# SiLU as one ScalarE activation, and layer 1's experts four slots apart

**Profile.** How to read it: one execution, slowest core, us unless ns; L and a number is a source line. 1 busy time by engine, 2 the same in 40 slices (tenths; PEclk the granted TensorE clock), 3 DMA queues, 4 the chain that set the end, 5 groups by cost and what they waited for, 6 DMA issues and landing times.

```text
span 1175.8 us, 27731 instructions
## 1 busy us (share of the span) xinstructions
PE 870.2 (74%) x11832; PEld 553.7 (47%) x11832; DVE 745.4 (63%) x1373; ACT 582.1 (50%) x942; POOL 427.4 (36%) x259
## 2 busy tenths in 40 slices
PE   4988986587687898559677889657768777544776
PEld 2566773244346675325334677424433667322333
DVE  6767776667546776567753777656752578673641
ACT  3216773643354776443254577364335478371254
POOL 5103663044320747022522365304341077502420
PEclk8988997789898999779899899778989889576899
DMA  7901110097023111059104111009702221009000
GB/s 275 253 1 38 54 42 20 1 293 235 3 57 78 52 57 38 1 183 314 34 2 109 48 49 56 20 0 274 246 2 56 65 83 58 20 26 312 22 2 10
DMA packets 52411, 102.60 MB, mean 87 GB/s; under 512 B 6216, under 2 KB 40152, under 8 KB 48424
## 3 DMA queue, kind: packets, MB, share of 16 engines
q1 hardware_dynamic: 52288, 100.83, 28.5%
HBM read 70.95 MB, written 29.87 MB: 86 GB/s over the span
## 4 chain that ended last, share of the span: by engine, by line
PE 44%; DVE 24%; ACT 14%; issue 7%; DMA 6%; POOL 4%; SPq 1%; DVEq 0%; ACTq 0%; POOLq 0%
PE PS L645 5%; PE PS L665 5%; DVE R L1511 4%; PE PS L650 4%; POOL RG L532 4%; PE PS L732 3%; PE PS L827 3%; PE PS L812 3%; PE PS L894 3%; ACT RG L1252 3%; PE PS L817 2%; PE PS L725 2%; DMA QR<-d_e 2%; DVE FB L1351 2%; PE PS L878 2%
## 5 line engine op out<-in xcount | busy, mean ns | idle before, releaser
L532 POOL TENSOR_TENSOR RG<-RG,MB 128x1024 f32<-128x1024 f32 x96 | 227.0, 2394 | 159.5 <-DMA MB<-d_m 159.5
L1511 DVE TRANSPOSE_TENSOR_REDUCE R<-RG 128x32 f32<-128x1024 f32 x128 | 158.0, 1239 | 85.2 <-ACT RG L1149 83.2
L1149 ACT ACTIVATE RG<-PS 128x512 f32<-128x512 f32 x256 | 146.1, 600 | 103.3 <-PE PS L732 79.0
L1663 DVE TENSOR_REDUCE M<-PS 128x1 f32<-128x512 f32 (+3 forms) x176 | 107.0, 638 | 72.9 <-PE PS L847 71.7
L1107 ACT ACTIVATE RG<-RG 128x1024 f32<-128x1024 f32 x128 | 134.2, 1060 | 19.8 <-POOL RG L532 19.4
L1252 ACT ACTIVATE RG<-PS 128x384 f32<-128x384 f32 (+1 forms) x192 | 89.4, 543 | 46.7 <-PE PS L880 46.2
L767 PE MATMUL PS<-RG,VP 128*32 128x64 f32 x4096 | 89.2, 231 | 30.4 <-ACT RG L1107 28.3
L725 PE MATMUL PS<-QBD,KS 128*128 128x64 bf16 x2048 | 101.6, 199 | 13.4 <-DMA QR<-d_e 12.1
L732 PE MATMUL PS<-QR,ET 128*128 128x32 bf16 x2560 | 105.2, 194 | 0.0
L725 PEld LDWEIGHTS PS<-QBD,KS 128*128 128x128 bf16 x2048 | 87.4, 102 | 37.0 <-issue 28.7
L845 PE MATMUL PS<-KS,QR 128*128 128x128 bf16 (+3 forms) x256 | 65.6, 312 | 46.5 <-DVE M L1663 33.9
(11 more groups left out here) (246 smaller groups left out, 1600.8 us busy)
## 6 DMA issues: line engine op xcount, KB each, us to landing
MB<-d_m SPq DMA_DIRECT2D x32, 512.0 KB, 3.7
MB<-d_w SPq DMA_DIRECT2D x16, 512.0 KB, 4.4
RG<-d_w SPq DMA_DIRECT2D x16, 512.0 KB, 12.4
d_c<-RG SPq DMA_DIRECT2D x28, 256.0 KB, 4.5
KS<-d_k SPq DMA_DIRECT2D x16, 384.0 KB, 5.6
QR<-d_e SPq DMA_DIRECT2D x8, 768.0 KB, 8.3
KS<-d_c SPq DMA_DIRECT2D x8, 768.0 KB, 8.8
QR<-d_c SPq DMA_DIRECT2D x8, 768.0 KB, 9.5
```

Of the source, the lines that this page charges most:

```text
L532: nc.gpsimd.tensor_tensor(tile, tile, MB[:, u % 2, :], ALU.subtract).then_inc(sub_pool, 1)
L1149: A(tile[:, :, g * NQ:(g + 1) * NQ], bank(B_S + n % NSB).rearrange("p (h q) -> p h q", h=H), ACT.Copy).then_inc(sc_copied, 1)
L1511: V.tensor_reduce(R1[:, kb, :], tile.rearrange("p (a c) -> p a c", c=32), AX.X, ALU.max, apply_transpose=True).then_inc(red_done, 1)
L1663: V.tensor_reduce(M1[:, :].rearrange("p (h t) -> p h t", t=T)[:, h0:h0 + heads, tile], bank(bank1(i), heads * width).rearrange("p (a k) -> ...
```

**Timings so far.**

| | before |
|---|---|
| median of 3 runs | 1168.62 us (1167.42 to 1178.18) |
| the profiled execution | 1177.62 us, span 1175.8 us, mean granted TensorE clock 0.884 |
| PE busy | 870.2 us, 74% |
| DVE busy | 745.4 us, 63% |
| ACT busy | 582.1 us, 50% |
| POOL busy | 427.4 us, 36% |
| chain that ended last, by engine | PE 44%, DVE 24%, ACT 14%, issue 7%, DMA 6%, POOL 4% |

**Computes.**

```python
def swiglu(x, w1, w2, w3):                      # layer 0, shared and 8 experts, hidden 256
    h = x @ w1
    return h * sigmoid(h) * (x @ w2) @ w3
...
    # layer 1: 8 experts, top 2, hidden 128
    for e in range(E):
        mask = (idx == e).astype(x.dtype)
        h = silu(einsum('tkd,hd->tkh', xs, w1[e]) + b1[e])
        x2 = einsum('tkh,dh->tkd', h, w2[e]) + b2[e]
        x3 = einsum('tkd,hd->tkh', xs, w3[e]) + b3[e]
        y = y + sum(x2 * x3 * mask[:, :, None], axis=1)
    z = silu(xt @ sw1.T) * (xt @ sw2.T) @ sw3.T
    return y + z
...
x = hidden_states                               # (4, 512, 128) f32
xn = layernorm(x)
x = x + L0_attn(xn) * silu(L0_ffn(xn))          # 16 heads, relative positions, softmax
xn = layernorm(x)
x = x + L1_attn(xn) * silu(L1_ffn(xn))          # causal, softmax
```

**Patch.**

`silu_at_once` is true for batch 0's feed-forward steps and for the tail steps of the others: there ACT takes Silu in one activation, into two buffers in turn, and DVE only multiplies by the second product. The steps inside layer 0's loop keep the tanh. The SiLU of the feed-forward sum is one activation in place. Layer 1's second shared step and its experts take Silu too (the experts with their bias, straight into one of two buffers), and an expert starts every fourth slot, from 0 to 28, with its output four slots later. The exponential of the linear-attention features (`exp_of_sigma`) moves behind the first exponentials of layer 1, and in batch 0 the routing exponential moves ahead of the feed-forward.

```diff
+def silu_at_once(c, s):
+
+    return c == 0 or s >= TAIL_STEPS
...
-EXPERT_AT = {e: (a, a + 1, a + 2, a + 6, a + 6) for e, a in enumerate((0, 6, 11, 17, 22, 28, 33, 39))}
+EXPERT_AT = {e: (a, a + 1, a + 4, a + 4) for e, a in enumerate(range(0, 32, 4))}
...
-        QMIN = region(3 * S, S)
+        QMIN = region(23 * S, S)
...
-        HE = HH[:, 0, 1, :]
+        HE = (HH[:, 0, 1, :], AA[:, :])
...
-                    pool.wait_ge(qexp_ready, due(qexp_ready, c))
-                    pool.wait_ge(qmax_ready, due(qmax_ready, c))
-                    nc.gpsimd.tensor_tensor(SG, QMAX, QMIN, ALU.add).then_inc(sg_ready, 1)
+
+            def sigma(c):
+                pool.wait_ge(qexp_ready, due(qexp_ready, c))
+                pool.wait_ge(qmax_ready, due(qmax_ready, c))
+                nc.gpsimd.tensor_tensor(SG, QMAX, QMIN, ALU.add).then_inc(sg_ready, 1)
...
                 added(E - 1)
                 if not last:
-                    pool.wait_ge(y_add, due(y_add, b))
+                    sigma(b + 1)
+                    pool.wait_ge(sg_ready, due(sg_ready, b + 1))
...
-                mm(bank(B_H), w("tw1", e * HID, HID), XS[:, e % 2, :], start=True, stop=True)
+                mm(bank(B_H), w("tw1", e * HID, HID), XS[:, e % 2, :], start=True, stop=True).then_inc(eh_ps, 1)
...
-                mm(bank(B_O), w("tw2", e * D, D), HE, start=True, stop=True).then_inc(fo1_ps, 1)
+                mm(bank(B_O), w("tw2", e * D, D), HE[e % 2], start=True, stop=True).then_inc(fo1_ps, 1)
...
-            def ffn_tanh(c, s):
+            def ffn_act(c, s):
                 act.wait_ge(hu_ps, due(hu_ps, c, s + 1))
-                if s:
-                    act.wait_ge(hh_ready, due(hh_ready, c, s))
-                elif c:
-                    act.wait_ge(ga_ready, due(ga_ready, c - 1))
-                A(TH0, bank(ffn_banks(c, s)[0]), ACT.Tanh, scale=0.5).then_inc(th_ready, 1)
-
-            def silu_tanh(c):
+                if silu_at_once(c, s):
+                    if c and s == TAIL_STEPS:
+                        act.wait_ge(hh_ready, due(hh_ready, c, s))
+                    elif s >= 2:
+                        act.wait_ge(hh_ready, due(hh_ready, c, s - 1))
+                    A((TH0, AA0)[s % 2], bank(ffn_banks(c, s)[0]), ACT.Silu).then_inc(th_ready, 1)
+                else:
+                    act.wait_ge(hh_ready, due(hh_ready, c, s) if s else due(hh_ready, c - 1))
+                    A(TH0, bank(ffn_banks(c, s)[0]), ACT.Tanh, scale=0.5).then_inc(th_ready, 1)
+
+            def silu_of_sum(c):
 
                 act.wait_ge(fo_used, due(fo_used, c))
-                A(TH0, GA[:, c % 2, :, :].rearrange("p t d -> p (t d)"), ACT.Tanh, scale=0.5).then_inc(ga_tanh, 1)
+                acc = GA[:, c % 2, :, :].rearrange("p t d -> p (t d)")
+                A(acc, acc, ACT.Silu).then_inc(ga_ready, 1)
...
-                    act.wait_ge(qmin_ready, due(qmin_ready, c))
-                    A(QMIN, QMIN, ACT.Exp).then_inc(qexp_ready, 1)
...
+            def exp_of_sigma(c):
+                act.wait_ge(qmin_ready, due(qmin_ready, c))
+                A(QMIN, QMIN, ACT.Exp).then_inc(qexp_ready, 1)
...
+            exp_of_sigma(0)
+            route_exp(0)
             for s in range(FFN_STEPS):
-                ffn_tanh(0, s)
-                if s == 2:
-                    route_exp(0)
-            silu_tanh(0)
+                ffn_act(0, s)
+            silu_of_sum(0)
...
-                def tanh1(s):
+                def shared1(s):
                     act.wait_ge(hu1_ps, due(hu1_ps, b, s + 1))
                     if s:
                         act.wait_ge(h1_r, due(h1_r, b, s))
                     elif b:
                         act.wait_ge(y1_r, due(y1_r, b - 1))
-                    A(TH[:, :], bank(B_H), ACT.Tanh, scale=0.5).then_inc(th1_r, 1)
+                    if s:
+                        A(TH[:, :], bank(B_H), ACT.Silu).then_inc(th1_r, 1)
+                    else:
+                        A(TH[:, :], bank(B_H), ACT.Tanh, scale=0.5).then_inc(th1_r, 1)
 
                 def expert_act(e):
 
-                    act.wait_ge(hu1_ps, due(hu1_ps, b, 3 + e))
+                    act.wait_ge(eh_ps, due(eh_ps, b, e + 1))
                     if e == 0:
                         act.wait_ge(h1_r, due(h1_r, b))
-                    else:
-                        act.wait_ge(sig1_r, due(sig1_r, b, e))
-                    A(TH[:, :], bank(B_H), ACT.Tanh, scale=0.5, bias=hb1[:, e:e + 1]).then_inc(th1_r, 1)
-                    act.wait_ge(th1_r, due(th1_r, b, 3 + e))
-                    if e:
-                        act.wait_ge(he_r, due(he_r, b, e))
-                    A(AA[:, :], TH[:, :], ACT.Identity, scale=0.5, bias=halfc).then_inc(sig1_r, 1)
+                        act.wait_ge(fo1_ps, due(fo1_ps, b, 1))
+                    elif e >= 2:
+                        act.wait_ge(fo1_ps, due(fo1_ps, b, e))
+                    A(HE[e % 2], bank(B_H), ACT.Silu, bias=w("b1", e, 1)).then_inc(he_r, 1)
+                    act.wait_ge(hu1_ps, due(hu1_ps, b, 3 + e))
                     if e >= 2:
                         act.wait_ge(y_c, due(y_c, b, e - 1))
-                    elif e == 0:
-                        act.wait_ge(fo1_ps, due(fo1_ps, b, 1))
                     A(C3[e % 2], bank(B_U), ACT.Identity, bias=w("b3", e, 1)).then_inc(c3_r, 1)
...
-                tanh1(1)
...
+                shared1(1)
...
-                        act.wait_ge(sg_ready, due(sg_ready, b + 1))
+                        act.wait_ge(qmin_ready, due(qmin_ready, b + 1))
+                        act.wait_ge(qmax_ready, due(qmax_ready, b + 1))
...
                         exp1(HEAD_AT[i])
+                        if HEAD_AT[i] == 0 and more:
+                            exp_of_sigma(b + 1)
...
-                link(V.tensor_scalar(w1[:, :], e2[:, :], 1.0, 2.0, ALU.add, ALU.mult))
+                link(V.tensor_scalar(w1[:, :], e2[:, :], 1.0, 2.0 if c else 1.0, ALU.add, ALU.mult))
...
+                if c:
+                    direct = W8[:, :, TAIL_STEPS // 2 - 1:E]
+                    link(V.tensor_scalar(direct, direct, 2.0, None, ALU.mult))
...
-                link(V.scalar_tensor_tensor(out=AA0, in0=TH0, scalar=1.0, in1=bank(ffn_banks(c, s)[0]), op0=ALU.add, op1=ALU.mult))
+                if silu_at_once(c, s):
+                    act_of_h = (TH0, AA0)[s % 2]
+                else:
+                    act_of_h = AA0
+                    link(V.scalar_tensor_tensor(out=AA0, in0=TH0, scalar=1.0, in1=bank(ffn_banks(c, s)[0]), op0=ALU.add, op1=ALU.mult))
                 if e >= 2:
                     dve.wait_ge(fo_ps, due(fo_ps, c, e - 1))
-                V.tensor_tensor(HH0[:, e % 2, fi, :], AA0, bank(ffn_banks(c, s)[1]), ALU.mult).then_inc(hh_ready, 1)
+                V.tensor_tensor(HH0[:, e % 2, fi, :], act_of_h, bank(ffn_banks(c, s)[1]), ALU.mult).then_inc(hh_ready, 1)
...
-            def silu(c):
-                acc = GA[:, c % 2, :, :].rearrange("p t d -> p (t d)")
-                dve.wait_ge(ga_tanh, due(ga_tanh, c))
-                V.scalar_tensor_tensor(out=acc, in0=TH0, scalar=1.0, in1=acc, op0=ALU.add, op1=ALU.mult).then_inc(ga_ready, 1)
-                dve.wait_ge(ga_ready, due(ga_ready, c))
...
+                    dve.wait_ge(ga_ready, due(ga_ready, b))
                 link(V.tensor_tensor(SS[:, a:z, :], SS[:, a:z, :], GA[:, b % 2, a:z, :], ALU.mult))
-                link(V.scalar_tensor_tensor(out=X[:, a:z, :], in0=SS[:, a:z, :], scalar=0.5, in1=X[:, a:z, :],
+                link(V.scalar_tensor_tensor(out=X[:, a:z, :], in0=SS[:, a:z, :], scalar=1.0, in1=X[:, a:z, :],
...
-                    link(V.scalar_tensor_tensor(out=AA[:, :], in0=TH[:, :], scalar=1.0, in1=bank(B_H), op0=ALU.add, op1=ALU.mult))
-                    link(V.tensor_scalar(AA[:, :], AA[:, :], 0.5, None, ALU.mult))
-                    V.tensor_tensor(HH[:, 0, s, :], AA[:, :], bank(B_U), ALU.mult).then_inc(h1_r, 1)
+                    if s:
+                        V.tensor_tensor(HH[:, 0, s, :], TH[:, :], bank(B_U), ALU.mult).then_inc(h1_r, 1)
+                    else:
+                        link(V.scalar_tensor_tensor(out=AA[:, :], in0=TH[:, :], scalar=1.0, in1=bank(B_H), op0=ALU.add, op1=ALU.mult))
+                        link(V.tensor_scalar(AA[:, :], AA[:, :], 0.5, None, ALU.mult))
+                        V.tensor_tensor(HH[:, 0, s, :], AA[:, :], bank(B_U), ALU.mult).then_inc(h1_r, 1)
...
-                def expert_h(e):
-                    dve.wait_ge(sig1_r, due(sig1_r, b, e + 1))
-                    dve.wait_ge(fo1_ps, due(fo1_ps, b, e + 1))
-                    V.scalar_tensor_tensor(out=HE, in0=bank(B_H), scalar=w("b1", e, 1), in1=AA[:, :],
-                                           op0=ALU.add, op1=ALU.mult).then_inc(he_r, 1)
```

(66 more changed lines are left out.)

**Estimate beforehand.** No engine is full where the change acts; alternation between engines sets the time. Experts 24 + tail 12 + opening 3 - table loads 6 = 33 us less, 1168.6 - 33 = 1136 us, range 1114 to 1160.

**After the run.** Run time went down by 3.5%.

The changed kernel takes 1131.33 us (median of 4 runs, 1128.21 to 1142.1), beside 1173.4 us for the kernel before in the same measurement. The ratio is 0.9647, 95% interval 0.9594 to 0.9700: about 41 us less. The forecast was 1136 us.

A forecast was written before the change was run, and what follows sets the result against it.

The forecast's parts named there:

- Two passes leave the chain, 1.48 us an expert: Layer 1's experts: second activation (0.73) and DVE multiply (0.75) leave the path, 1.48 us an expert, 11.8 us a batch.
- TensorE's work remains, so I count half, 24 us: Layer 1's experts: PE's work and exponentials still set slots 33 to 53, so half counts: 6 us a batch, 24 in all.
- Tail 12 us, opening 3 us: Tail: 4 us less in each of three batches, 12; batch 0's opening gains only at its ends, 3 us.
- Ten table loads, 6 us exposed: Silu needs its own table: ten loads of 1.283 us, about half hidden under waits, 6 us exposed.
- The way to the other side: Experts in 32 slots wait for POOL and weights, all loads exposed (12.8 us), PE's clock falls: 1182 us; slower 0.05.

**Why the prediction was right, and which of its terms was too small.**

The time came near where it was forecast (1136 us forecast, 1131.33 us measured). That the two are only 5 us apart is in part luck: the forecast started from 1168.6 us for the kernel before, which took 1173.4 us in this measurement. The gain was 41 to 42 us where 33 were forecast.

**The main cause.** Layer 1's experts in Silu form. With the experts' part of the change undone, and opening and tail left as changed, the kernel took 1167.9 us, 0.9947 of before; with all of it, 0.9647. The Silu form by itself, in the old slots, makes 31 us of the 35 between them (0.9947 - 0.9680 = 0.0267). In tanh form an expert was a chain over three engines: output product, hidden and gate product on TensorE, tanh and Identity on ScalarE, a multiply on VectorE, and only then the next output. With tanh experts in the new slots the trace shows it as a closed loop of 5.4 us from one expert to the next. The Silu form takes the Identity (0.73 us) and the multiply (0.75 us) out of it.

**"Two passes leave the chain, 1.48 us an expert": right.** With Silu made to wait for both products, as the tanh did, one ScalarE pass more for each expert lengthened the loop from 3.9 to 4.56 us and the kernel from 1126.5 to 1136.2 us; the loop with Identity and multiply takes 5.4 us, so the two are worth about 1.5 us together.

**"TensorE's work remains, so I count half, 24 us": this is the step that failed.** Undone, the experts' part is worth 0.9947 - 0.9647 = 0.0300, or 35 us, and in the traces 338.5 - 298.5 = 40.0 us between the first score maximum and the last exponential. The term was halved on the ground that TensorE's own work remains. But the row of before had shown TensorE idle for 13.9 of 47.5 us, in a window with six experts, and most of that was there to be won: in the changed kernel, in the window with all eight experts, it is idle for 4.2 of 37.0 us.

**The placement.** The forecast didn't part form and slots. The form does nearly all: Silu experts left in the old slots took 1138.7 us (0.9680), tanh experts in the new slots 1161.3 us (0.9880). Four slots an expert help only an expert that fits into them. With Silu, the slots save 16 table loads of 1.283 us, 20.5 us of ScalarE; in the traces the stretch is 9.3 us shorter, and the medians don't resolve the difference (0.9680, interval 0.9601 to 0.9760, against 0.9647, 0.9594 to 0.9700).

**"Tail 12 us, opening 3 us": borne out in the traces, not resolved in the times.** Setup and tail shrank from 241.8 to 229.6 us over the batches, the opening from 89.3 to 86.5 us. With the tail's steps put back to tanh, setup and tail took 238.4 us, but the kernel 1138.0 us (0.9669), which can't be told from the changed kernel's 0.9647.

**"Ten table loads, 6 us exposed": the number was right, the price isn't shown and may be more.** The loads rose from 13 to 23. In the changed kernel seven of the ten new ones stand on the chain, 9.0 us. With the experts as before but the new loads in place, the stretch from the first score maximum to the last exponential grew by 6.3 us, 338.5 against 332.2; in it lie only the four loads back to Exp (5.1 us) and an exponential of 0.6 us that the change moved there in three batches. That is also why opening and tail, 15 us shorter by the traces, bring only about 6 us in the kernel's time when they are changed alone (0.9947, interval 0.9911 to 0.9984). Silu shares no table with Exp here, but it does with tanh: tanh experts run right behind Silu without a load. The Trainium skill, "ScalarE activation tables: per-element evaluation and per-set limits", section "What a function is on this engine", puts two functions in different sets one load of 1283 ns apart; every one of the 23 loads in this trace took that. The same section says that an instruction costs the same whichever table it reads, and the trace agrees: tanh on a 128x512 tile took 594 ns, Silu 596.

**The way to the other side** (experts held up by POOL and by the transfers of their weights, the clock falling, 1182 us) was half real: POOL's three operations of 1.27 us stand on the changed kernel's chain in front of the experts, and a transfer kept POOL waiting for 1.04 us. But POOL's 3.68 us an expert are far below the 5.4 us of the old loop, so POOL limits the gain and can't turn it. With POOL's mask multiply cut to a quarter of its columns the kernel took 1121.8 us (0.9519). The mean clock didn't fall: 0.95 in the window with all eight experts, 0.93 in that of before, and 0.883 against 0.884 over the kernel.

**What to carry to other kernels.**

Where engines take turns on one item, add up the loop from one item to the next; a pass taken out of it is worth its full length until the next slower thing sets the pace, so look for that thing's own period (here POOL, three operations in 3.68 us) instead of halving the gain by feel. Packing items closer in a fixed order brings little while the loop is longer than the room that they get. A function with a table of its own pays if its uses are gathered: here ten loads, seven of them on the chain (9.0 us), in a net gain of 41 us.

**What the runs showed of the hardware that wasn't expected.**

In the changed kernel an expert's Silu waits for the hidden product alone. A kernel with one edit, in which it waits for the gate product too (the late wait), was not slower: 1126.46 us, 0.9540 of before against 0.9647. In the changed kernel the first experts come 3.67 and 3.56 us apart, no further than the 3.68 us that POOL needs; with the late wait they come 3.9 us apart. But two things fell on the changed kernel in batch 1 between its later experts, and neither on the late wait. The timeline of its DVE (start, us, line, operation) has the first:

```profile
560.57 0.21 DVE L1344 CAST NMP<-NR 32x128 bf16<-32x128 f32 x1
560.82 1.36 DVE L1345 TENSOR_TENSOR NMP<-NR,NMP 32x128 bf16<-32x128 f32 x1
```

and the timeline of its POOL the operation beside it:

```profile
560.77 1.26 POOL L566 TENSOR_TENSOR HH<-HH,MB 128x512 f32<-128x512 f32 x1 [1.57 <-ACT HH L1219]
```

With the late wait the same subtraction took 0.28 us. In the changed kernel POOL's multiply runs from 560.77 to 562.03 us, and the subtraction (from 560.82, 1.36 us) ends 0.15 us behind it: one small operation of DVE waited out one of POOL's. That is the whole of 6.35 - 5.27 = 1.08 us between the two kernels' intervals from the sixth to the seventh expert product in batch 1 (the sixth of seven intervals). It is so in all four batches. With POOL's multiply cut to 128 columns, the subtraction beside it took 0.55 us, and again ended 0.14 us behind it:

```profile
553.07 0.45 POOL L566 TENSOR_TENSOR HH<-HH,MB 128x128 f32<-128x128 f32 x1 [2.57 <-ACT HH L1219]
553.11 0.55 DVE L1345 TENSOR_TENSOR NMP<-NR,NMP 32x128 bf16<-32x128 f32 x1
```

The kernel before had such a wait too, one subtraction earlier (1.25 us, at 582.11 us in batch 1). Over the nine traces 24 of the 144 subtractions on such 32x128 tiles ran beside an operation of POOL, and each ended 0.14 to 0.15 us behind it; the other 120 took 0.28 us. The Trainium skill, "GPSIMD Engine Reference", section "1. Specifications", says that POOL shares its SBUF interfaces with DVE and that they contend when a DVE instruction has two SBUF inputs; this one has, and the traces agree.

The second is TensorE's clock. The windows of the changed kernel (length, then busy PE, PEld, DVE, ACT, POOL, clock, DMA share, GB/s):

```profile
557.00:563.00 6.00, 3.67 (x20) 1.77 (x19) 5.11 (x10) 1.38 (x2) 4.43 (x4) 1.00 0.02 4
563.50:568.00 4.50, 4.50 (x10) 1.53 (x9) 1.77 (x4) 0.70 (x2) 0.00 (x0) 0.62 0.02 5
568.00:571.00 3.00, 2.35 (x13) 1.02 (x12) 2.41 (x5) 0.95 (x2) 2.25 (x2) 1.00 0.00 0
```

Behind a stretch in which TensorE was busy for 3.67 of 6.00 us, the wait for that subtraction among its gaps, the granted clock fell to 0.62 on average, so to its lower level of 1.2 GHz for most of the 4.5 us, and a hidden product took 1.58 us where it takes 0.86. That makes the last interval between expert products 5.86 us; in batches 2 and 3 of the same run it is 4.17. The subtraction's wait is in those batches too, so it doesn't bring the fall by itself. With the late wait the clock stayed at 1.00 up to the last expert of batch 1 and fell behind it (0.57 from 589 to 597 us), and over the whole kernel the mean is 0.883 in both profiled executions: what differs is where the low stretches lie. This is read from the traces; no run forced it, and whether it is the reason for 0.9540 against 0.9647 was not tried.
